# Selective-scan hybrid on eight cores: ScalarE copies the carried columns, and the order within each slot changes

## The edit

- `keep`, the copy of the carried columns, moves from VectorE to ScalarE. It stands at the start of a slot, behind the decays.
- `history`, three columns in front of `un`, moves from VectorE to ScalarE too.
- In each slot ScalarE now issues `half_decay` (the decay that goes to PSUM) right after `decays`, ahead of everything else; before, it stood behind the copies, visits, squares and waits of the slot. Two `scale` pieces move from slot 4 to slot 5, the square from slot 12 to 13, the turned B rows (`turned_rows`) from slot 9 to 1.
- On TensorE `turn_rows` moves from slot 9 to 1, the convolution's pieces shift by up to one slot, `turn_x` from 8 to 9; `step`, `turn_x`, `back`, `project` and the second half of the convolution now come behind the slot's `gather`.
- VectorE does both `gated` products in slot 11 (11 and 12 before). The preparation banks of the two halves are swapped, and some waits follow the new order.

```diff
-PE_AT = dict(dbl=0, conv=((0, 0, 0), (1, 0, 1), (1, 0, 2), (2, 0, 3), (2, 1, 0), (3, 1, 1), (3, 1, 2), (4, 1, 3)),
-             gate=5, step=6, turn_x=8, turn_rows=9, back=(10, 10), out=12, centre=12, var=14, first_sums=3)
-ACT_AT = dict(rows=0, sums=2, visit=5, turned=9, leaky=10, square=12, spread=13, rstd=14,
+PE_AT = dict(dbl=0, turn_rows=1, conv=((1, 0, 0), (1, 0, 1), (2, 0, 2), (2, 0, 3), (3, 1, 0), (3, 1, 1), (4, 1, 2), (4, 1, 3)),
+             gate=5, step=6, turn_x=9, back=10, out=12, centre=12, var=14, first_sums=3)
+ACT_AT = dict(rows=0, turned_rows=1, sums=2, visit=5, leaky=9, turned_x=9, history=12, square=13, spread=13, rstd=14,
               scaled=((0, 6, 0), (0, 6, 1), (1, 6, 2), (1, 6, 3), (1, 7, 0), (2, 7, 1), (3, 7, 2), (3, 7, 3), (3, 8, 0),
-                      (4, 8, 1), (4, 8, 2), (4, 8, 3), (10, 14, 0), (10, 14, 1), (11, 14, 2), (11, 14, 3), (11, 15, 0),
-                      (12, 15, 1), (12, 15, 2), (13, 15, 3), (15, 3, 0), (15, 3, 1), (15, 3, 2), (15, 3, 3)))
-DVE_AT = dict(step_x=8, gated=(11, 12), residual=13, statistics=14, normed=15)
+                      (4, 8, 1), (10, 14, 0), (10, 14, 1), (11, 14, 2), (11, 14, 3), (11, 15, 0),
+                      (12, 15, 1), (12, 15, 2), (13, 15, 3), (15, 3, 0), (15, 3, 1), (15, 3, 2), (15, 3, 3)),
+              visit_scaled=((8, 2), (8, 3)))
+DVE_AT = dict(step_x=8, gated=11, residual=13, statistics=14, normed=15)
...
         def conv_bank(t, h):
-            return ring[h] if t in FIRST else y_bank[h] if t in SECOND else prep[h]
+            return ring[h] if t in FIRST else y_bank[h] if t in SECOND else prep[1 - h]
 
         def z_bank(t, h):
-            return (ring[2], dtx_bank)[h] if t in FIRST else prep[h]
+            return (ring[2], dtx_bank)[h] if t in FIRST else prep[1 - h]
...
                         pe.wait_ge(S["y_done"], OPEN + (t - 3) * HALVES)
-                        pe.wait_ge(S["brow_ready"], OPEN + t - 1)
+                        pe.wait_ge(S["dtx_copied"], OPEN + (t - 1) * 2)
...
-                def turn_rows(t):
+                def turn_rows(t, end):
 
                     if t in FIRST:
                         pe.wait_ge(S["zs_ready0"], OPEN + t + 1)
                     else:
-                        pe.wait_ge(S["dtx_copied"], OPEN + t * 2 + 1)
+                        pe.wait_ge(S["normed_ready"], OPEN + min(t + 2, end))
+                        pe.wait_ge(S["y_done"], OPEN + max(t - 2, 0) * HALVES)
...
                             turn_back(*nxt, 0)
                         if has1 and m == AT["dbl"]:
                             dbl(t + 1, end)
-                        if has1 and m == AT["step"]:
-                            step(t + 1, 0)
-                            step(t + 1, 1)
                         if has1 and m == AT["turn_rows"]:
-                            turn_rows(t + 1)
-                        if q and m == AT["back"][0]:
-                            back(t - 1, 0, has1)
-                        if q and m == AT["out"]:
-                            project(t - 1)
+                            turn_rows(t + 1, end)
                         for at, h, k in AT["conv"]:
                             if has2 and m == at and h == 0:
                                 conv(t + 2, h, k)
                         if turn:
                             turn_back(*nxt, 1)
-                        for at, h, k in AT["conv"]:
-                            if has2 and m == at and h == 1:
-                                conv(t + 2, h, k)
-                        if has1 and m == AT["gate"]:
-                            gate(t + 1, 0, has2)
-                            gate(t + 1, 1, has2)
-                        if has1 and m == AT["turn_x"]:
-                            turn_x(t + 1, 0)
-                            turn_x(t + 1, 1)
                         if q and m < 2:
                             gather(t - 1, N - 2 + m)
                         if m == AT["first_sums"]:
@@ -584,8 +565,23 @@
                                 gather(t, n)
                         if m >= AT["first_sums"]:
                             gather(t, m - 2)
-                        if q and m == AT["back"][1]:
+                        for at, h, k in AT["conv"]:
+                            if has2 and m == at and h == 1:
+                                conv(t + 2, h, k)
+                        if has1 and m == AT["gate"]:
+                            gate(t + 1, 0, has2)
+                            gate(t + 1, 1, has2)
+                        if has1 and m == AT["step"]:
+                            step(t + 1, 0)
+                            step(t + 1, 1)
+                        if has1 and m == AT["turn_x"]:
+                            turn_x(t + 1, 0)
+                            turn_x(t + 1, 1)
+                        if q and m == AT["back"]:
+                            back(t - 1, 0, has1)
                             back(t - 1, 1, has1)
+                        if q and m == AT["out"]:
+                            project(t - 1)
                         if has3 and m == AT["centre"]:
                             centre(t + 3)
...
+                def keep(t, g):
+
+                    act.wait_ge(S["scan_done"], OPEN + t * PAIRS + (g + 1) * GROUP * HALVES)
+                    at = (t * N + g * GROUP) % WRING
+                    act.copy(kept[:, g * GROUP * HALVES:(g + 1) * GROUP * HALVES],
+                             work[:, at:at + GROUP, :, CH - 1].rearrange("p g h -> p (g h)")).then_inc(S["kept"], 1)
+
+                def history(t):
+
+                    if t % NJ == 0:
+                        act.wait_ge(S["conv_ready1"], OPEN + max(t - 1, 0))
+                        act.mul(un[:, 0:HIST], ones[:, 0:HIST],
+                                neg_beta[:, stage_of(t):stage_of(t) + 1]).then_inc(S["history_ready"], 1)
+                    elif t % 2 == 0:
+                        act.wait_ge(S["normed_ready"], OPEN + t)
+                        act.wait_ge(S["conv_ready1"], OPEN + t - 1)
+                        act.copy(un[:, 0:HIST], un[:, 2 * CH:2 * CH + HIST]).then_inc(S["history_ready"], 1)
+
...
                             decays(*ahead)
+                        if nxt[1] not in TURNED and nxt[0] < end:
+                            half_decay(*nxt)
+                        if m == 0 and q:
+                            keep(t - 1, N // GROUP - 1)
+                        elif m and m % GROUP == 0:
+                            keep(t, m // GROUP - 1)
                         if has1 and m == AT["rows"]:
                             rows(t + 1)
+                        if has1 and m == AT["turned_rows"]:
+                            turned_rows(t + 1)
                         if q and m == AT["sums"]:
                             copy_sums(t - 1)
+                        for at, n, b in AT["scaled"]:
+                            of = t if at < n else t + 1
+                            if m == at and of < end:
+                                scale(of, n, b)
                         if has1 and m == AT["visit"]:
                             act.preload_act_table_set(SILU_TABLES)
                             if has2:
                                 for h in range(HALVES):
                                     silu_x(t + 2, h)
+                            for n, b in AT["visit_scaled"]:
+                                scale(t, n, b)
                             for h in range(HALVES):
                                 silu_z(t + 1, h)
                             soft_visit(t + 1)
-                        if has1 and m == AT["turned"]:
+                        elif m == AT["visit"]:
+                            for n, b in AT["visit_scaled"]:
+                                scale(t, n, b)
+                        if has3 and m == AT["leaky"]:
+                            leaky(t + 3)
+                        if has1 and m == AT["turned_x"]:
                             for i in range(2):
                                 turned_x(t + 1, i)
-                            turned_rows(t + 1)
-                        if has3 and m == AT["leaky"]:
-                            leaky(t + 3)
+                        if has3 and m == AT["history"]:
+                            history(t + 3)
+                        if has1 and m == AT["spread"]:
+                            spread(t + 1)
                         if has3 and m == AT["square"]:
                             square(t + 3)
-                        if has1 and m == AT["spread"]:
-                            spread(t + 1)
                         if has3 and m == AT["rstd"]:
                             rstd(t + 3)
-                        if nxt[1] not in TURNED and nxt[0] < end:
-                            half_decay(*nxt)
-                        for at, n, b in AT["scaled"]:
-                            of = t if at < n else t + 1
-                            if m == at and of < end:
-                                scale(of, n, b)
...
 
```

(55 more changed lines are left out.)

## The computation

```python
B, C, H, W = (4, 128, 64, 64); E, N, R, K = (256, 16, 8, 4)
def _stage(x, i, ...):
    xn = leaky_relu(batch_norm(x))                       # over batch and positions
    u = xn.transpose(0, 2, 3, 1).reshape(B, L, C)
    un = layer_norm(u) * ln_gamma[i] + ln_beta[i]
    xm, z = split(un @ W_in[i])
    xm = silu(causal_depthwise_conv(xm, conv_w[i]) + conv_b[i])     # 4 taps
    dbl = xm @ W_xp[i]
    dt = softplus(dbl[..., :R] @ W_dt[i] + b_dt[i])
    Bm, Cm = dbl[..., R:R + N], dbl[..., R + N:]
    dA = exp(dt[..., None] * -exp(A_log[i]))
    dBx = dt[..., None] * Bm[:, :, None, :] * xm[..., None]
    h = scan over positions of  h = dA_t * h + dBx_t                # E x N states
    y = einsum('ben,bn->be', h, C_t) + Dp[i] * xm
    return u + (y * silu(z)) @ W_out[i]
```

## The kernel as it stood

| what | value |
|---|---|
| median of three timed runs | 3164.67 us |
| the profiled execution's own time / its span | 3122.5 us / 3120.7 us |
| span of the eight cores | 3112.2 to 3120.7 us |
| VectorE busy | 2451.2 us (79%) |
| TensorE busy | 2336.6 us (75%) |
| ScalarE busy | 1975.5 us (63%) |
| hardware DMA queue, share of 16 engines | 45.8% |
| mean granted TensorE clock, cores | 0.882 to 0.892 |

### One profiled run, no edit

One profiled execution on the slowest core, in us unless ns is written; L12 is line 12 of the kernel. 1 busy time (PEld: TensorE's weight loads), 2 busy tenths in 40 slices (PEclk: granted clock), 3 DMA queues, 4 the chain that ended last, 5 costly groups with the idle time before them and its releaser, 6 DMA issues. The chain is left out here.

```text
span 3120.7 us, 35463 instructions; the slowest of 8 cores (3112.2 to 3120.7 us)
## 1 busy us (share of the span) xinstructions
PE 2336.6 (75%) x10537; PEld 1450.0 (46%) x10537; DVE 2451.2 (79%) x2651; ACT 1975.5 (63%) x3462; POOL 2017.7 (65%) x1074
## 2 busy tenths in 40 slices
PE   4677677776777777777777777767677776799999
PEld 2445455454544454454444544553445445433332
DVE  3888889888898888898888988992988899543334
ACT  2766667676776667766677766753767676455541
POOL 0777778777787877787777877881878688500000
PEclk9888888888988889888998889877888888899999
DMA  4655555555555555555555555641755455000000
GB/s 129 165 124 122 120 123 137 132 119 123 123 139 127 125 117 136 132 125 129 118 135 134 122 119 124 146 112 33 174 131 124 116 135 120 19 1 0 0 1 14
DMA packets 80126, 337.52 MB, mean 108 GB/s; under 512 B 10664, under 2 KB 12864, under 8 KB 58944
## 3 DMA queue, kind: packets, MB, share of 16 engines
q1 hardware_dynamic: 79936, 335.26, 45.8%
HBM read 292.24 MB, written 42.99 MB: 107 GB/s over the span
## 5 line engine op out<-in xcount | busy, mean ns | idle before, releaser
L1061 POOL TENSOR_TENSOR hc<-work,bc_ring 128x1024 f32<-128x1024 f32 x640 | 1509.7, 2359 | 532.4 <-DVE work L920 476.1
L920 DVE TENSOR_TENSOR_SCAN work<-work,kept,bank 128x512 f32<-128x512 f32 x770 | 967.3, 1262 | 66.3 <-PE bank L501 44.3
L516 PE MATMUL bank<-ident,hc 128*128 128x128 f32 x5120 | 739.3, 295 | 32.2 <-POOL hc L1061 31.9
L516 PEld LDWEIGHTS bank<-ident,hc 128*128 128x128 f32 x5120 | 663.3, 155 | 211.7 <-issue 169.0
L739 ACT ACTIVATE work<-dt_s,A_s 128x512 f32<-128x512 f32 x880 | 592.8, 709 | 8.9 <-DVE kept L927 8.4
L920 DVE TENSOR_TENSOR_SCAN work<-bank,kept,bp 128x512 f32<-128x512 f32 x350 | 444.0, 1269 | 183.0 <-ACT bank L749 183.0
L1051 POOL TENSOR_TENSOR bp<-dtx,bc_ring 128x512 f32<-128x512 f32 x400 | 509.6, 1274 | 98.3 <-DMA bc_ring<-bc_rows_dram 97.3
L501 PE MATMUL bank<-ident,scaled 128*128 128x128 f32 x1920 | 306.0, 293 | 302.6 <-DVE work L920 220.8
L501 PEld LDWEIGHTS bank<-ident,scaled 128*128 128x128 f32 x1920 | 230.0, 149 | 418.9 <-issue 234.5
L724 ACT ACTIVATE scaled<-dtx_T,B_T 128x256 f32<-128x256 f32 x960 | 422.0, 495 | 0.0
L749 ACT ACTIVATE bank<-dt_s,A_s 128x512 f32<-128x512 f32 x400 | 272.8, 682 | 129.7 <-DVE work L920 128.0
(11 more groups left out here) (195 smaller groups left out, 2524.7 us busy)
## 6 DMA issues: line engine op xcount, KB each, us to landing
bc_ring<-bc_rows_dram SPq DMA_DIRECT2D x160, 1024.0 KB, 7.6
bc_ring<-bc_rows_dram SPq DMA_DIRECT2D x80, 768.0 KB, 6.5
bc_rows_dram<-xp_rows SPq DMA_DIRECT2D x40, 1024.0 KB, 7.8
bc_ring<-bc_rows_dram SPq DMA_DIRECT2D x80, 512.0 KB, 5.0
XS<-in_x_dram SPq DMA_DIRECT2D x32, 256.0 KB, 7.3
work<-in_x_dram SPq DMA_DIRECT2D x2, 2048.0 KB, 18.9
XO<-in_x_dram SPq DMA_DIRECT2D x1, 2048.0 KB, 9.2
bc_ring<-in_x_dram SPq DMA_DIRECT2D x1, 2048.0 KB, 27.5
```

The lines of the kernel that those rows point to most:

```text
L516: last = mm(y_bank[h][:, b * P:(b + 1) * P], hc[:, g % HRING, h, b * P:(b + 1) * P], ident[:, :], is_transpose=True, start=n == 0 and b == ...
L920: dve.tensor_tensor_scan(slot, decay, update, kept[:, k:k + 1] if t % NJ else zero_c, ALU.mult, ALU.add).then_inc(S["scan_done"], 1)
L1061: TT(hc[:, g % HRING, :, :], work[:, g % WRING, :, :], spread_row(t, c_row(n)).rearrange("p (o c) -> p o c", o=1).to_broadcast([P, HALVES, ...
```

## Timing with the edit

The edit saved 14.7% of the run time.

The changed kernel took 2675 us (2674.61 and 2675.09 us) against about 3120 us: 445 us less. The recorded ratio, 0.8526 with a 95% interval of 0.837 to 0.8682, is wide and low because it also counts a run of 3164.67 us of the kernel before; 2675 / 3120 is 0.857.

The account below looks back on a forecast made before the run. GpSimd was taken as the limit, 203.5 us of 260 in four tiles; at 89% busy that gives 229 us, 12% less, so 305 us off a loop of about 2,600: from 3164.67 to 2860 us, range 2760 to 2980.

Parts of the forecast that it names:

- The copies are on the path: Loop, between scans: VectorE's 320 copies, 344.7 us in all, are on the path; without them 229 - 34 = 195 us.
- A ScalarE copy of four elements costs less than 495 ns: Carried columns on ScalarE: each copy under a 128x256 multiply's 495 ns, so under 16 us for 32, ScalarE at most 197.
- The second gain: Scan's wait for ScalarE's PSUM decay, 24.5 us in 260, once per tile behind the square; decay now issued ahead of it.
- Four engines can't be packed full: Four-tile stretch: engines at 75 to 79% of the old 260 us can't all fill; GpSimd at about 89%, giving 229 us.
- the sum: Loop: 203.5 / 0.89 = 229 us for four tiles, 12% less; 305 us off about 2,600, from 3164.67 to 2860.
- GpSimd becomes the new limit: Four-tile stretch: GpSimd limits with 203.5 us of 260, TensorE at 191 and ScalarE up to 197 close by.
- The strongest way to the other side: Copies tie ScalarE to VectorE's scans in a ring as long as the old: 3230 us; slower by over 2%: 0.02.

## Looking back

### Why the prediction was wrong

**The main cause.** The kernel went from 3120 to 2675 us, 445 us, in two parts that add up. The order of work within the slots gave 271 us: with the copies put back on VectorE and everything else new the kernel took 2848.6 us. The copy of the carried columns gave the other 174 us: moved alone to ScalarE in the old kernel it brought 3120 to 2947.5. The largest piece of the order's part comes of a stand of TensorE. In the old list TensorE stood 201.0 us, 5 us per tile, in front of the projection (the matmul with `w_out`), because VectorE made the second gated product, its input, only in slot 12; behind the projection stood a gather (the transposes that sum GpSimd's products) and a centring (the matmul that takes the layer norm's mean off), which GpSimd and ScalarE wanted. In the changed kernel TensorE stands 1.6 us there. The old kernel with TensorE's projection and its transposes of dtx put behind the slot's gather, and both of VectorE's gated products in slot 11, took 2885.7 us, 235 us less, the largest single part of the gain. In the changed kernel the projection put back ahead of the gather and both gated products in slot 12 (the transposes of dtx left where they are) cost 112 us and raised GpSimd's wait for scans from 73.8 to 188.0 us. In both runs TensorE's list and VectorE's gated product moved together, so which of the two cures brings how much is not shown.

**The copies are on the path: without them VectorE has 195 us of work in place of 229 in four tiles.** Half right. VectorE lost 302 us of busy time when the copies alone went to ScalarE (2451.2 to 2148.7), but the kernel only 173 us. In the old order VectorE soon stood for something else: its wait that the profile calls "issue" rose from 21.0 to 131.5 us, behind another stand of TensorE's, in front of the gate (the matmul with `w_z`), where it now waited 78.4 us for ScalarE and had not waited before. In the new order GpSimd became the limit. That a group stood on the nearly full engine made its 345 us a ceiling, not the gain.

**A ScalarE copy of four elements costs less than 495 ns.** Right: 183 ns, 58.6 us in all.

**The second gain is the PSUM decay issued ahead of the square.** The symptom was right, the cure wrong. The scan's 202 us of waiting for that decay disappeared. But the early issue is not what removed it: with the decay put back to the end of the slot the changed kernel took 2646 us, 29 us less. In the old kernel the early decay alone brought 86 us; with the projection already behind the gather and both gated products in slot 11 it brought 2 us (2885.7 to 2883.4). The decay was late because ScalarE stood at the square, the square stood for TensorE's centring, and the centring stood behind the projection, which waited for VectorE's second gated product. The prediction followed the chain to the centring and stopped there.

**Four engines can't be packed full; GpSimd reaches about 89%.** This is the step that failed: the sum took 203.5 / 0.89 = 229 us for four tiles, 12% less. GpSimd's busy time in 260 us went from 203.51 to 246.63, which is 94.9%, so the loop shrank by 1 - 203.51 / 246.63 = 17.5%, not 12%. Of a loop of some 2,600 us that is 455 us, against the 305 forecast and 445 measured. The 89% was taken from VectorE in the old kernel (88%), and that kernel lost 5 us per tile to a stand that the change removes: the old kernel's packing was not a property of the loop. Two smaller slips: 12% of 2,600 us is 312 us and not 305, and the sum started from 3164.67 us, 45 us above the 3120 of the runs that the 2675 is compared with; from 3120 the same sum would give 2815 us, still 140 too high.

**GpSimd becomes the new limit.** Right. All of its work is unchanged (2017.7 and 2011.2 us), and its idle time ahead of `hc`, its product with the C row, fell by 445.4 us, equal to the gain.

**The strongest way to the other side: ScalarE, tied to the scans, becomes a ring as long as the old one.** It did not: in the changed kernel ScalarE waits 17.2 us in all in front of the copies.

**Why a copy of four elements took 1 us on VectorE.** It stood behind GpSimd's running product. Copies and products of the kernel before (timeline, first VectorE's, then GpSimd's):

```profile
1309.91 1.46 DVE L927 COPY kept<-work 128x4 f32<-128x4 f32 x1
...
1317.17 1.49 DVE L927 COPY kept<-work 128x4 f32<-128x4 f32 x1
...
1323.29 1.44 DVE L927 COPY kept<-work 128x4 f32<-128x4 f32 x1
```

```profile
1308.98 2.37 POOL L1061 TENSOR_TENSOR hc<-work,bc_ring 128x1024 f32<-128x1024 f32 x1 [0.58 <-DVE work L920]
...
1316.28 2.35 POOL L1061 TENSOR_TENSOR hc<-work,bc_ring 128x1024 f32<-128x1024 f32 x1
...
1320.02 4.69 POOL L1061 TENSOR_TENSOR hc<-work,bc_ring 128x1024 f32<-128x1024 f32 x2 [1.38 <-DVE work L920]
```

The copies end at 1311.37, 1318.66 and 1324.73 us, the products at 1311.35, 1318.63 and 1324.71. All ten copies between 1300 and 1375 us end 0.02 to 0.03 us after a GpSimd instruction. With a reduction over one element in the copy's place, still on VectorE, the same columns cost 145 ns and the old kernel took 2957.8 us, within 10 us of the one whose copies went to ScalarE. The Trainium skill, page "SBUF — State Buffer", section "Who interferes with whom", states that a VectorE copy can take a port pair shared with GpSimd, held for a whole instruction, and that a reduction on trn2 never does. The trace agrees, with 1077 ns against 145.

**What stays open.** The projection and the transposes of dtx behind the gather, with both gated products in slot 11, bring 235 of the order's 271 us; the remaining 37 (2885.7 to 2848.6) were not taken apart, but for the gather ahead of gate and step, worth 14 us in the changed kernel. Which share of the 235 belongs to VectorE's earlier gated product, which to the projection's place and which to that of the transposes of dtx was not measured. An estimate from one tile of the old kernel: TensorE was free at 1344.63 us and the first gated product started at 1344.87; two of them in a row take 1.25 us, so with the second right behind the first TensorE would have stood 1.5 us in place of 5.28, and the earlier gated product alone would take away most of the stand. Why the changed kernel is 29 us faster with the late decay is not shown either.

### What to carry to other kernels

When an in-order engine stands for an input that is late, look at what stands behind it in its list: the 5 us per tile that TensorE stood in front of the projection were charged in the profile to ScalarE's decay, to VectorE and to GpSimd, three engines further on. Follow the chain of waits until it ends at an engine that waits for something that is truly late, and put the ready work first or bring the late input forward. A very small instruction with a mean far over its least time (1077 ns for four elements, 144 ns at its shortest) can be standing for another engine, and another form of it can be nearly as good as moving it (2957.8 against 2947.5 us). And don't take the packing of the old loop as that of the new one when the change removes the stand that made it.

### What the runs showed of the hardware

VectorE's copy of 128x4 elements from SBUF to SBUF took 1077 ns on average beside a busy GpSimd, and its reduction of the same elements 145 ns.

The granted TensorE clock was low after TensorE's stand. Windows of the kernel before and of the changed one over the projection (us, PE busy, clock, DMA):

```profile
1349.90:1353.10 3.20, 3.19 (x4) 0.56 0.89 225
```

```profile
1383.90:1387.50 3.60, 3.60 (x7) 0.53 0.41 89
```

The projection ran near the lower of the two levels (1.2 GHz of 2.4), after TensorE had stood 5.28 us in the first case, and 2.01 us in the second, just ahead of the gather. In a tile where it had stood for only 0.89 us ahead of the gather and 0.49 us ahead of the projection (the old kernel with the projection behind the gather and both gated products in slot 11) the same four matmuls took 1.98 us, against 3.37 and 3.64 us in the two windows. So in these tiles TensorE's stand cost more than its own length, by 1.4 to 1.7 us, and the mended list didn't avoid that cost in every tile: a projection matmul takes 1064 ns on average in the kernel before, 838 in the changed one.
